# Two-batch transformer block: one of P*V's three evictions moved to VectorE, V's products spread over the heads and cut in halves, two centrings moved to ScalarE

## The diff under test

The summed heads become 28 instead of 25: heads 0, 13 and 14 leave PLAIN. Of a summed head's three copies, VectorE makes one (`bring_up`, after the second burst), and ScalarE makes the other two and waits for VectorE's before the last. VectorE's transpose of tile 4 goes behind tile 6's maximum, so that tiles 4 and 5 are transposed there one after the other. V's products of a group run one head later, in heads 4u-3 to 4u for group u, one pair of row tiles in each head (before, heads 1, 14 and 15 had two pairs); of each pair the first half comes before the scores of tile 1, the second half behind them. ScalarE centres the eight row tiles of batch 1 in head 12, and those of batch 0 in head 29, where VectorE did. The Q and K projections of pair 7 go back into the common order. SyncE's stores and GpSimd's weight splits (left out here) move by a head to match.

```diff
-        PLAIN = (0, 11, 12, 13, 14, 29, 30)
+        PLAIN = (11, 12, 29, 30)
         STEPS = {5: 0, 6: 1, 7: 2}
...
-            return h + 1 + 2 * summed(h)
+            return h + 1 + summed(h)
...
         NQ = 4
+        BY_HALVES = (0, NP - 1, NP)
         def proj_of(g, n):
-            return ((("k", 0), ("q", 0), ("k", 1), ("q", 1)) if g % NP == 0 else
+            return ((("k", 0), ("q", 0), ("k", 1), ("q", 1)) if g in BY_HALVES else
                     (("k", 0), ("k", 1), ("q", 0), ("q", 1)))[n]
...
-        for n in range(NQ):
-            del PROJ_AT[2 * (NP - 3) + 1 + (n + 1) // 2, 7 * ((n + 1) % 2)]
-        for n, (at_tile, bank) in enumerate((((NH - 5, 7), 3), ((NH - 4, 0), 2), ((NH - 4, 1), 0), ((NH - 4, 7), 3))):
-            PROJ_AT[at_tile] = [(NP - 1, n, bank)]
-
-        V_AT = {(0, 0): (0, 0, 1), (0, 1): (0, 1, 0), (0, 2): (0, 2, 3), (0, 3): (0, 3, 2), (1, 1): (1, 0, 0), (1, 5): (1, 1, 3), (14, 1): (4, 0, 0), (14, 5): (4, 1, 3), (15, 1): (4, 2, 0), (15, 5): (4, 3, 3)}
+        V_AT = {(0, 0): (0, 0, 1), (0, 1): (0, 1, 0), (0, 2): (0, 2, 3), (0, 3): (0, 3, 2)}
         for u in range(1, US):
-            if u != 4:
-                for i in range(4):
-                    if u > 1 or i > 1:
-                        V_AT[4 * (u - 1) + i, 1] = (u, i, 0)
+            for i in range(4):
+                V_AT[4 * (u - 1) + i + 1, 1] = (u, i, 0)
...
-            at = [(0, t - 1)] if h == 0 and t < 5 else {1: [(h, 1)], 6: [(h, 5)]}.get(t, [])
+            at = [(0, t - 1)] if h == 0 and t < 5 else [(h, 1)] if t == 1 else []
             return [V_AT[a] for a in at if a in V_AT]
...
-            if 2 <= n < 6:
-                eng.wait_ge(a_lz, 4 * n - 4)
+            if n < 6:
+                eng.wait_ge(a_lz, 4 * n + 4)
             else:
-                eng.wait_ge(d_lz, 4 * n + 4 if n < 2 else 4 * n - 12)
+                eng.wait_ge(d_lz, 4 * n - 20)
...
                 pool.wait_ge(m_w[m], 16 * (g + 1))
-                if g % NP == 1:
+                if g - 1 in BY_HALVES:
                     pool.wait_ge(s_qkv, NQ * g - m)
...
                 g = h // 2 + 2
-                if g == NP + 1:
+                if g in (NP, NP + 1):
                     if h % 2:
...
                     split_w(g, 1 - h % 2)
-                if h % 4 == 3 and h < HS - 8:
-                    split_v(h // 4 + 2)
+                if h % 4 == 0 and 0 < h < HS - 4:
+                    split_v(h // 4 + 1)
                 if h > 0:
...
                 m = "qk".index(kind)
-                if n == 0 or proj_of(g, n - 1)[0] != kind and (n < 2 or g % NP):
+                if n == 0 or proj_of(g, n - 1)[0] != kind and (n < 2 or g not in BY_HALVES):
                     pe.wait_ge(p_w[m], g + 1)
...
-            def project_v(u, i, bank):
-                if i == 0:
+            def project_v(u, i, bank, parts=(0, 1)):
+                if i == 0 and 0 in parts:
                     pe.wait_ge(p_wv, u + 1)
-                for j in range(2):
+                for j in parts:
                     for c, (l, r) in enumerate(TERMS):
...
                                       wv_s[r][:, k, :], start=(c == 0 and k == 0), stop=(c == 2 and k == KD - 1))
-                last.then_inc(s_v, 1)
+                if 1 in parts:
+                    last.then_inc(s_v, 1)
...
                             pe.wait_ge(d_qkv, NQ + 2)
-                        elif t == 1:
-                            pe.wait_ge(a_op, 4 * (h - 2) + 3)
-                        project_v(u, i, W[:, bank, :])
+                        project_v(u, i, W[:, bank, :], (1,) if h > 1 and t == 1 else (0, 1))
                     for g, n, bank in [] if t == 7 and early(h) else PROJ_AT.get((h, t), []):
-                        if t == 1:
-                            pe.wait_ge(a_op, 4 * (h - 2) + 3)
+                        if (h, t) == (NH - 3, 0):
+                            pe.wait_ge(d_hl, 6)
                         elif t == 0 and h == NH - 2:
...
                             pe.wait_ge(d_hl, 4 + 2 * (h - NH + 4) + 1)
-                        elif h > 0 and (h, 5) in V_AT:
-                            u, i, _ = V_AT[h, 5]
-                            pe.wait_ge(a_v, 4 * u + i + 1)
                         project(g, n, W[:, bank, :])
+                    if t == 0 and h > 1 and (h, 1) in V_AT:
+                        u, i, bank = V_AT[h, 1]
+                        pe.wait_ge(a_op, 4 * (h - 2) + 3)
+                        if h == NH - 3:
+                            pe.wait_ge(d_hl, 6)
+                        project_v(u, i, W[:, bank, :], (0,))
                     for turns in (TURN_X, TURN_Z):
...
                             if turns is TURN_X:
-                                pe.wait_ge(d_z, 12 + 4 * (c // 2))
+                                pe.wait_ge(a_z, 4 + 4 * (c // 2))
                                 turn_rows(W[:, bank, :], X[:, 1, :, :], c // 2, c % 2).then_inc(s_tr, 1)
...
                 if c in (4, 6):
-                    act.wait_ge(s_qkv, NQ * NP - 3 + c // 2)
+                    act.wait_ge(s_qkv, NQ * NP - 6 + c)
                 nc.scalar.copy(hT[0][:, k, by_col(n)], bank).then_inc(a_hh, 1)
...
                 else:
-                    for to, of, col in ((DH, 0, 0), (0, DH, 2 * P)):
-                        nc.scalar.copy(OTF[to:to + DH, BANK:2 * BANK].rearrange("p (a n) -> p a n", a=4),
-                                       W[of:of + DH, :, col:col + P]).then_inc(a_ot, 1)
+                    nc.scalar.copy(OTF[DH:P, BANK:2 * BANK].rearrange("p (a n) -> p a n", a=4), W[0:DH, :, 0:P]).then_inc(a_ot, 1)
+                    act.wait_ge(d_ot, summed(h))
                     nc.scalar.copy(OTF[:, 0:BANK].rearrange("p (t a i) -> p a t i", a=4, i=Q),
...
+            def less_mean(to, b, t, signal):
+
+                n = NT * b + t
+                nc.scalar.activation(to, X[:, b, t, :], ACT.Identity, bias=mr[:, n:n + 1], scale=rs[:, n:n + 1]).then_inc(signal, 1)
+
             def centre(n):
...
                     t = 4 * (n % 2) + i
-                    nc.scalar.activation(z[:, t, :], X[:, b, t, :], ACT.Identity, bias=mr[:, NT * b + t:NT * b + t + 1],
-                                         scale=rs[:, NT * b + t:NT * b + t + 1]).then_inc(a_lz, 1)
+                    less_mean(z[:, t, :], b, t, a_lz)
...
                         gain(c // 2, c % 2, W[:, bank, :])
+
+                    if h == NH - 4 and t < 4:
+                        act.wait_ge(d_rs, 4)
+                        for i in (2 * t, 2 * t + 1):
+                            less_mean(X[:, 1, i, :], 1, i, a_z)
+                    if (h, t) == (HS - 3, 2):
+                        act.wait_ge(d_lr, 2)
+                        act.wait_ge(s_qkv, NQ * GS)
+                        act.wait_ge(p_wv, US)
+                    if h == HS - 3 and 2 <= t < 6:
+                        for i in (2 * t - 4, 2 * t - 3):
+                            less_mean(z0[:, i, :], 0, i, a_lz)
                     exp(h, t)
...
+            def bring_up(h):
+
+                dve.wait_ge(s_pv, 8 * (h + 1))
+                dve.wait_ge(s_op, 4 * h)
+                V.tensor_copy(OTF[0:DH, BANK:2 * BANK].rearrange("p (a n) -> p a n", a=4), W[DH:P, :, 2 * P:3 * P]).then_inc(d_ot, 1)
+
             def invert(h):
...
                             split_qkv(g, n, W[:, bank, :])
-                    if t > 0 and not (t == 3 and h > 0 or t == 5 and summing):
+                    if t > 0 and not (t == 3 and h > 0 or t in (5, 6) and summing):
                         turn(*divmod(NT * h + t - 1, NT))
                     if t == LAST_BURST and summing:
-                        turn(h, t)
+                        bring_up(h - 1)
+                    if t == 6 and summing:
+                        turn(h, 4)
+                        turn(h, 5)
                     if h > 0 and t == 1:
...
                         dve.wait_ge(d_rs, 3)
-                    if h == NH - 4 and t < 4:
-                        for i in (2 * t, 2 * t + 1):
-                            centre(X[:, 1, i, :], X[:, 1, i, :], NT + i, d_z)
+                        V.scalar_tensor_tensor(mr[:, NT:2 * NT], mv[:, NT:2 * NT, 0], -1.0, rs[:, NT:2 * NT],
+                                               ALU.mult, ALU.mult).then_inc(d_rs, 1)
                     if (h, t - 1) in TURN_X:
...
                         invert_sd(0)
-                    if (h, t) == (HS - 3, 2):
-                        dve.wait_ge(s_qkv, NQ * GS)
-                        dve.wait_ge(p_wv, US)
-                    if h == HS - 3 and 2 <= t < 6:
-                        for i in (2 * t - 4, 2 * t - 3):
-                            centre(z0[:, i, :], X[:, 0, i, :], i, d_lz)
                     if (h, t - 1) in TURN_Z:
...
                 split_m(0, j, SCB[j])
+            bring_up(HS - 1)
             ca_sub(0)
...
             ca_sum(0)
```

(18 more changed lines are left out.)

## The computation

```python
h = layernorm(x, ln1_g, ln1_b)
q, k, v = (split_heads(h @ w) for w in (sa_wq, sa_wk, sa_wv))
P = softmax(einsum('bihd,bjhd->bhij', q, k) * 64 ** -0.5)
x = merge_heads(einsum('bhij,bjhd->bihd', P, v)) @ sa_wo + sa_bo + x
x = cross_attention(layernorm(x, ln2_g, ln2_b), ctx) + x
p = layernorm(x, ln3_g, ln3_b) @ ff_w1 + ff_b1
x = (p[..., :1024] * gelu(p[..., 1024:])) @ ff_w2 + ff_b2 + x
```

## Baseline

| | before |
|---|---|
| time, median of 3 runs (lowest, highest) | 1022.4 us (1021.33, 1022.47) |
| profiled execution: its own time, its span | 1022.12 us, 1020.2 us |
| PE, DVE, ACT, POOL busy | 965.8 (95%), 801.1 (79%), 641.7 (63%), 432.3 us (42%) |
| granted clock of TensorE, mean | 0.997 |
| output projection of the 7 PLAIN heads (L703, 112 instructions) | 31.1 us busy |
| output projection of the 25 summed heads (L717, 400 instructions) | 50.2 us busy |
| copies of 64x512 (L1050), of 128x512 (L1052), on ACT | 582 and 586 ns each |
| centring on DVE in head 12 (L1241, 8 of X), in head 29 (L1241, 8 of z0) | 553 ns each, 397 ns each |
| centring on ACT, later in the kernel (L1093) | 600 ns each |

### Profiler output for the unedited kernel

How to read it: one execution, slowest core, us unless ns; L and a number is a source line. 1 busy time by engine, 2 the same in 40 slices (tenths; PEclk the granted TensorE clock), 3 DMA queues, 4 the chain that set the end, 5 groups by cost and what they waited for, 6 DMA issues and landing times.

```text
span 1020.2 us, 29707 instructions
## 1 busy us (share of the span) xinstructions
PE 965.8 (95%) x12770; PEld 745.1 (73%) x12770; DVE 801.1 (79%) x915; ACT 641.7 (63%) x1177; POOL 432.3 (42%) x405
## 2 busy tenths in 40 slices
PE   7999999999989999999999999988999999999997
PEld 6666776677766777667776667665688889888887
DVE  4688888889989877889888799998958898554433
ACT  4757766777767666777677777776754554443322
POOL 5114654555553344656545455442442355700000
PEclk9999999999999999999999999999999999999999
DMA  8695456476364644563564653674200001100000
GB/s 183 179 198 132 112 102 129 100 141 130 71 135 76 144 109 101 117 134 95 103 138 100 141 120 70 126 190 92 69 32 12 1 21 43 42 1 21 22 17 26
DMA packets 178115, 96.28 MB, mean 94 GB/s; under 512 B 141120, under 2 KB 158016, under 8 KB 177600
## 3 DMA queue, kind: packets, MB, share of 16 engines
q1 hardware_dynamic: 177984, 94.38, 42.6%
HBM read 56.60 MB, written 12.58 MB: 68 GB/s over the span
## 4 chain that ended last, share of the span: by engine, by line
PE 55%; issue 17%; POOL 11%; ACT 9%; DVE 7%; DMA 0%; SPq 0%; ACTq 0%; DVEq 0%; POOLq 0%
PE W L690 16%; PE SC L770 8%; PE SC L661 8%; PE W L780 4%; PE W L627 4%; PE W L637 3%; ACT f_raw L1064 3%; PE W L949 3%; POOL X L515 3%; POOL QKT L461 3%; PE SC L758 2%; ACT PR L1035 2%; PE W L703 2%; DVE nmax L1271 2%; ACT OTF L1050 1%
## 5 line engine op out<-in xcount | busy, mean ns | idle before, releaser
L1035 ACT ACTIVATE PR<-SC,nmax 128x1024 f32<-128x1024 f32 x256 | 285.9, 1117 | 161.5 <-DVE nmax L1271 158.0
L1271 DVE TENSOR_REDUCE nmax<-SC 128x1 f32<-128x1024 f32 x256 | 305.3, 1207 | 88.2 <-PE SC L661 85.3
L1276 DVE STREAM_TRANSPOSE PR<-PR 128x1024 f32<-128x1024 f32 x256 | 314.4, 1234 | 10.8 <-ACT PR L1035 1.1
L690 PE MATMUL W<-PR,V 32*64 32x256 f32 x8192 | 242.7, 381 | 4.7 <-ACT QKF L1009 2.4
L515 POOL TENSOR_TENSOR X<-f_raw,X 128x512 f32<-128x512 f32 x128 | 161.8, 1289 | 181.6 <-ACT f_raw L1064 181.6
L661 PE MATMUL SC<-QKT 64*128 64x512 f32 x768 | 227.1, 418 | 6.9 <-ACT PR L1035 6.9
L661 PE MATMUL SC<-QKS 64*128 64x512 f32 x768 | 226.9, 417 | 6.0 <-ACT PR L1035 6.0
L690 PEld LDWEIGHTS W<-PR,V 32*64 32x64 f32 x8192 | 188.4, 133 | 53.5 <-issue 28.8
L661 PEld LDWEIGHTS SC<-QKT 64*128 64x128 f32 x768 | 130.2, 185 | 40.5 <-ACT PR L1035 16.6
L661 PEld LDWEIGHTS SC<-QKS 64*128 64x128 f32 x768 | 130.2, 185 | 39.9 <-ACT PR L1035 18.9
L503 POOL TENSOR_TENSOR OTF<-OTF 128x512 f32<-128x512 f32 x25 | 32.3, 1291 | 169.1 <-ACT OTF L1052 169.1
(11 more groups left out here) (138 smaller groups left out, 1647.4 us busy)
## 6 DMA issues: line engine op xcount, KB each, us to landing
V<-scratch_v SPq DMA_DIRECT2D x128, 256.0 KB, 4.9
QKS<-QKT SPq DMA_DIRECT2D x96, 256.0 KB, 3.8
scratch_v<-VST SPq DMA_DIRECT2D x32, 256.0 KB, 4.8
wo<-in_L_xattn_sa_wo_dram SPq DMA_DIRECT2D x64, 64.0 KB, 3.8
f_raw<-in_L_xattn_ff_w_dram SPq DMA_DIRECT2D x12, 256.0 KB, 2.9
X<-in_x_dram SPq DMA_DIRECT2D x4, 512.0 KB, 5.0
w_raw<-in_L_xattn_sa_wk_dram SPq DMA_DIRECT2D x16, 128.0 KB, 4.1
w_raw<-in_L_xattn_sa_wq_dram SPq DMA_DIRECT2D x16, 128.0 KB, 3.8
```

The lines of the kernel that those rows point to most:

```text
L690: last = mm(W[cols, a, on:on + 2 * P], V4[s][rows, blk, :], PR[rows, NT * s:NT * s + NT, Q * blk:Q * blk + Q], start=(blk < 2), stop=(blk ...
L1035: nc.scalar.activation(PR[:, NT * s + t, :], SC[t % 2][:, :], ACT.Exp, bias=nmax[:, t % 4:t % 4 + 1], accum_out=den[:, s, t:t + 1]).then_i ...
L1271: V.tensor_reduce(nmax[:, t % 4:t % 4 + 1], SC[t % 2][:, :], AX, ALU.max, negate=True).then_inc(d_max, 1)
L1276: V.transpose(tile, tile).then_inc(d_tr, 1)
```

## On the chip

New time over old: 0.9741, so faster.

The changed kernel takes 995.4 us (median of 4 runs, 993.19 to 996.23); the kernel before, on the same chip, 1021.87 us (1019.88 to 1022.47). The ratio is 0.9741, with a 95% interval of 0.9719 to 0.9763, so 26.5 us are gone. The profiled execution's span is 994.1 us.

What follows compares the result with a forecast made beforehand. The prediction took TensorE as close to the bound in steady heads. Gains of 14 us (copy and V's halves), 4 us (PLAIN heads) and 3 us (centring and V's pairs) made 21 us, so 1001.5 us, range 991 to 1013.

Steps and rivals of the forecast that it cites:

- the bound: Steady heads: TensorE busy 20.48 of 21.34 us, so waits that block it are worth at most 0.86 us a head.
- the main step: Copies after the second burst: one on VectorE beside ScalarE's first shortens the step by about 0.58 us.
- The copy on VectorE: Summed heads: shorter copy row plus V's halves (0.15 us a head), about 24 heads by 0.6 us, 14 us.
- Room on VectorE: Steady heads: 18.79 us plus a copy of some 0.6 stays below 20.48; the transpose that leaves frees the slot.
- Fewer PLAIN heads: Three heads leaving PLAIN: output projection 2.0 us instead of 4.4, partly taken back by the longer gather; 4 us.
- Centring and V's pairs: Centring off VectorE in heads 12 and 29, V's pairs no longer doubled in 14 and 15: perhaps 3 us.
- The way to the other side: VectorE's late copy makes ScalarE wait, 0.3 us or so in each of 28 heads: 1030 us; chance of slower 0.06.

## Looking back

### Why the prediction was right

The forecast was 1001.5 us, within 991 to 1013; the kernel took 995.4 us against 1021.87 before. The direction, the bound and the main step were right. That the sum came within 6 us is partly luck: of the 21 us forecast, one term was 4 us too large, one 3 us too small, and some 7 us of the gain stood in no term or in one that was far too small.

**The main cause.** Two things made most of the 26.5 us. First, in a summed head (P*V in two halves, three eviction copies) one of the three copies left ScalarE for VectorE and, with it, a transpose moved out of the copy's way: put into the old kernel alone, these two made it 9.4 us faster (1012.25 against 1021.65 us), and with the three copies put back on ScalarE the new kernel lost 10.0 us (1005.39 us). Second, TensorE's work in the long heads shrank: with heads 0, 13 and 14 put back to one copy and a projection of 128 rows (PLAIN), the new kernel lost 6.7 us (1002.08 us). With the centring back on VectorE it lost 2.8 us (998.19 us), with V's products whole again 0.2 us (995.62 us, within the spread of the runs). That is 19 of 26 us.

The 7 that are left were not run by themselves, and the traces place only part of them. Three heads (1, 14, 15) no longer make a second pair of V's products. By the lengths of heads 1 and 2 together, 14 and 15, the old kernel with the copy on VectorE and V doubled up (44.78, 24.87 and 24.83 us) is 1.39, 1.42 and 1.43 us longer than the new one with the same PLAIN heads and V spread and in halves (43.39, 23.45 and 23.40 us): 4.2 us. Against this, heads 12 and 13 took over a pair each and are together 2.6 us longer (25.70 and 24.61 us against 23.62 and 24.09, with the centring on VectorE in both kernels). If all of that is the pairs', which was not run by itself, some 1.6 us are left. Heads 16 and 24 are 0.7 and 1.4 us shorter in the first pair of kernels (21.11 and 20.78 us against 21.83 and 22.19), for a reason that no run shows. The rest, some 4 us, is open.

**The bound.** The prediction said that TensorE is close to being the bound in a steady head, 20.48 us busy of 21.34, and that waits are worth at most 0.86 us. A steady head now takes 20.75 us with TensorE busy for 20.53 and idle for 0.22. Right.

**The copy on VectorE.** The prediction read the three copies in a row, 0.58, 0.58 and 0.59 us, as the wait of 0.55 us before the projection, and gave 0.6 us a head for the shorter row together with V's halves, 14 us in 24 heads. In a steady head that is right: the wait, 12.7 us in 23 heads before, is gone, with the copy and its order alone it gained 0.49 us (21.35 to 20.86), and V's halves give another 0.10 (20.87 us with V whole, 20.77 with the halves). The row of copies shrank by 0.48 us, from 1.80 to 1.32 us from the first copy's start to the last one's end, and not by a whole copy: VectorE's copy takes 0.69 us where ScalarE's took 0.58, and ScalarE's last copy waits for it. What was mis-sized is the sum over the heads: 9.4 us for the copy and 0.2 for the halves, not 14. In the traces only 20 heads gained 0.45 us or more by the copy (head 12, where the clock changed as well, left out); heads 9 and 26 gained under 0.1, and heads 13 to 15, whose copies had not changed there, nothing. That the copy should be shared at all is also what the Trainium skill advises ("TensorEngine Tiling (Array Packing)", PSUM Bottleneck): it tells to use both ScalarE and VectorE to empty PSUM. The trace agrees, by those 0.49 us a head.

**Room on VectorE.** The prediction saw 18.79 us of VectorE's work in a head of 21.34 and said that the transpose which leaves its place frees the slot. It treated this as a side remark, and it carried the result: with the copy on VectorE and the transpose left directly behind it, the kernel took 1021.22 us, so 25.8 us are lost through the order of instructions that VectorE executes in either case. VectorE was busy for 19.42 of 21.79 us there, so it had room by the sum. But it stood 0.81 us for the end of the burst of P*V products, and the maximum of the next tile started 1.88 us after the copy's start instead of 0.73. The Trainium skill ("PSUM — Partial Sum Buffer", Engine vs sequencer instructions) says that VectorE's queue is strictly first in, first out; the trace agrees, with the transpose waiting 0.81 us behind a copy that it does not need. The way to the other side that the prediction named, VectorE late and ScalarE waiting for it, is close to this; what really waited there was the exponential behind the late maximum, and the projection's eviction behind that. Without the copy the order gives nothing: with three copies on ScalarE and the new order a steady head took 21.27 us against 21.35 before, and V's halves account for that.

**Fewer PLAIN heads.** The prediction counted 4.4 us of output projection in a PLAIN head against 2.0 in a summed one, 7.2 us for three heads, took some off for the longer gather of the copies, and put down 4 us. Measured: 6.7 us (1002.08 against 995.4 us). The step that failed is the deduction: in the new kernel TensorE shows no wait for the gather in heads 14 and 15. The scores of two tiles (1.59 us of TensorE) stand between the burst and the projections, and the gather of a summed head needs 1.39 us from the burst's end. These heads had no slack on TensorE (24.4 of 24.8 us busy in heads 14 and 15), so nearly all that left it counted.

**Centring and V's pairs.** Together they got 3 us. The kernel lost 2.8 us with the centring back on VectorE. In heads 11 to 13 that is 2.1 us (72.20 against 70.11), and there TensorE's granted clock stayed at 1.00 in both kernels; in heads 29 and 30 the clock differed, so the rest is not shown to be the centring's. V's pairs come on top with the 4.2 us less 2.6 above, which the prediction did not separate; it also named heads 14 and 15 and not head 1. One stand of TensorE is gone as well, 1.80 us at the start of head 12, where a projection had to be evicted before the first burst; with the centring on VectorE, its end gives next to nothing: the stretch from tile 1 of head 11 to tile 1 of head 12 took 22.00 us with the stand and 21.89 us without.

### What to carry to other kernels

Before an eviction is shared with a second engine, look at what stands behind it in that engine's queue: an instruction that waits for a late event holds up all that follows it there, so the urgent work goes directly behind it, and work that can be put off goes behind that and not between, whatever the engine's total. A gain is read head by head, or stage by stage: where an engine has no idle time, nearly every us taken from it counts, work that moves to another stage costs there what it saved here, and where a gather runs beside work that is longer, it costs nothing. A copy that moves to another engine is priced by that engine's own rows, not by those of the engine that it leaves.

### What the runs showed of the hardware

A copy of 64x512 float32 out of PSUM takes 693 ns on VectorE and 578 ns on ScalarE. From the table of the Trainium skill ("VectorE: DVE Perf Modes", The TRN2 errata) one would estimate (120 + 512) / 0.96 = 658 ns and (172 + 512) / 1.2 = 570 ns; the measured ones are 5% and 1% above these.

In the kernel before, TensorE's granted clock fell to its lower level (0.50, 1.2 GHz) in head 12, behind the 1.80 us in which it stood. The windows show it, in the columns length, PE, PEld, DVE, ACT, POOL (busy us), granted clock, DMA share and GB/s:

```profile
296.00:299.00 3.00, 1.69 (x10) 0.81 (x8) 3.00 (x5) 1.31 (x4) 2.92 (x4) 1.00 0.79 190
299.00:301.00 2.00, 1.51 (x39) 1.41 (x47) 2.00 (x4) 1.33 (x3) 1.92 (x3) 0.72 1.33 223
301.00:303.00 2.00, 2.00 (x49) 1.77 (x41) 2.00 (x3) 0.56 (x1) 1.84 (x4) 0.50 1.37 210
```

The burst that began at 299.49 took 5.40 us there, and 3.7 us in other heads. With the copy alone in the old kernel a wait of the same length stands in this place, and the clock stayed at 1.00 there, so the stand alone did not settle it; head 12 was 1.04 us shorter in that run. The new kernel has neither the wait nor the fall in this place.

In heads 29 and 30 the granted clock falls in every kernel here, with means from 0.91 to 0.99 in a head, and the two heads together took from 44.96 to 47.59 us; a difference of 1 or 2 us there cannot be put to a change in the kernel.
